# The LSTM's gate products moved ahead of its last context rows, and unused products added in idle times of five other stages

## The diff under test

In the block ahead of the LSTM's steps the products of the gates come first on TensorE, and those of the last context rows, which wait for VectorE's clearing of three banks, follow them. `same_place`, the weights of the unused products, is made in the first block, so that the first cross-attention can have such products too. Unused products are added: in both cross-attentions 5 ahead of the first scores, 6 ahead of the first transposes and 6 ahead of the last tile's output; 10 ahead of the transposes of the norm that ends the first cross-attention (`busy=4`); 11 more where the second mixture waits for its tokens to come back; 13 more in the last route. In the rope self-attention 13 stand ahead of the wait for the second half of the queries, where 6 stood behind it.

```diff
@@ self_attention, TensorE
                 if rope:
                     pe.wait_ge(S["k_rotated"], 2)
                     queries(1)
+                    pe.wait_ge(S["act_values"], 1)
+                    pe.wait_ge(S["dve_values"], 1)
+                    stay_busy(env, 13, SUMS[0])
                     pe.wait_ge(S["q_ready"], 2)
...
-                stay_busy(env, 6 if rope or qk_rope else 2, TURNED[0])
+                stay_busy(env, 6 if qk_rope else 2, TURNED[0])
                 scores(2)
@@ cross_attention, TensorE
                 keys_values(0)
+                stay_busy(env, 5, 4)
                 scores(0)
                 keys_values(1)
+                stay_busy(env, 6, 4)
                 for k in range(BATCH):
...
+                stay_busy(env, 6, bank_of(0, VALUE))
                 tile_out(TILES - 1)
@@ route, TensorE
-                    stay_busy(env, 14, 5)
+                    stay_busy(env, 14 if capacity is not None else 27, 5)
@@ scattered_experts, TensorE
-                    stay_busy(env, 18, SPARE)
+                    stay_busy(env, 29, SPARE)
                     for i in range(3):
                         pe.wait_ge(fetched[i], LOADED)
                         stay_busy(env, 5, SPARE)
@@ context_lstm, TensorE
-                pe.wait_ge(S["cleared"], 1)
-                for j in range(4):
-                    last = nc.tensor.matmul(PS[32 * j:32 * j + 8, CTX, 0:D], ctxT[:, 8 * j:8 * j + 8, KEYS - 1],
-                                            w("oc"), start=True, stop=True)
-                last.then_inc(S["last_rows_done"], 1)
                 for i in range(4):
                     for half in range(2):
                         n = 2 * i + half
...
                                          ).then_inc(S["gx_done"], 1)
+                pe.wait_ge(S["cleared"], 1)
+                for j in range(4):
+                    last = nc.tensor.matmul(PS[32 * j:32 * j + 8, CTX, 0:D], ctxT[:, 8 * j:8 * j + 8, KEYS - 1],
+                                            w("oc"), start=True, stop=True)
+                last.then_inc(S["last_rows_done"], 1)
@@ the first block, VectorE (and taken out of the first cross-attention's on_vector)
                 dve.wait_ge(x_loaded, 3 * LOADED)
+                nc.vector.tensor_copy(env.same_place[:, :].rearrange("p (b q) -> p b q", q=SEQ),
+                                      over(env.c("fold"), 1, [P, PER_TILE, SEQ]))
@@ level0
                 cross_attention(env, "L0x_", X, ctx_flat, qT, 16, 16 ** -0.5, True,
-                                lambda t: Norm(env, t, X, zT, pieces=LAST_ALONE), Early())
+                                lambda t: Norm(env, t, X, zT, pieces=LAST_ALONE, busy=4), Early())
```

More of the change, by code:

```diff
@@ L2456, in on_vector @@
                                       over(env.c("block_of"), 1, [P, 16 * TILES, 4]))
-                nc.vector.tensor_copy(env.same_place[:, :].rearrange("p (b q) -> p b q", q=SEQ),
-                                      over(env.c("fold"), 1, [P, PER_TILE, SEQ]))
                 nc.vector.tensor_copy(env.later[:, :], env.c("causal"))
```

## The computation

```python
x = x + _L0_xattn_ref(_layernorm(x), ctx, ctx, ...)   # 8 heads of 16 over the 257 context rows
x = x + _L0_attn_ref(...);  x = x + _L0_ffn_ref(...)
x = x + _L1_xattn_ref(_layernorm(x), ctx, ...)        # 16 heads of 8 over the context
x = x + _L1_attn_ref(...);  x = x + _L1_ffn_ref(...)  # mixture of 16 experts
x = x + _L2_xattn_ref(_layernorm(x), ctx, ...)        # LSTM with attention to the context
x = x + _L2_attn_ref(...);  x = x + _L2_ffn_ref(...)  # mixture of 8 experts
x = x + _L3_xattn_ref(_layernorm(x), ctx, ctx, mask, ...)
x = x + _L3_attn_ref(...)                             # 16 heads, causal, with rope
x = x + _L3_ffn_ref(...)                              # best two of 8 experts

def _L2_xattn_ref(x, context, W_ih, W_hh, b_ih, b_hh, Wq, Wout, b_out):
    def attend(h):
        q = h @ Wq.T
        alpha = softmax(einsum('bc,bsc->bs', q, context))
        ctx = einsum('bs,bsc->bc', alpha, context)
        return tanh(concatenate([ctx, h], -1) @ Wout.T + b_out)
    def step(carry, x_t):
        h, c, attn = carry
        gates = concatenate([x_t, attn], -1) @ W_ih.T + b_ih + h @ W_hh.T + b_hh
        i, f, g, o = split(gates, 4, axis=-1)
        c = sigmoid(f) * c + sigmoid(i) * tanh(g)
        h = sigmoid(o) * tanh(c)
        out = attend(h)
        return (h, c, out), out
    return scan(step, (h0, h0, h0), xs)               # 32 steps

def _L3_attn_ref(x, Wq, Wk, Wv, Wo):
    q, k, v = (heads(einsum('bsd,ed->bse', x, W)) for W in (Wq, Wk, Wv))
    q, k = apply_rope(q, positions), apply_rope(k, positions)
    att = softmax(where(causal, einsum('bhqd,bhkd->bhqk', q, k) * scale, -inf))
    return einsum('bsd,ed->bse', joined(einsum('bhqk,bhkd->bhqd', att, v)), Wo)
```

## The kernel as it stood

| | before |
|---|---|
| device time, median of 3 runs (lowest to highest) | 1304.86 us (1304.23 to 1306.16) |
| the profiled execution: its time, its span | 1306.89 us, 1305.1 us |
| TensorE's matmuls busy | 1126.5 us, 86% of the span |
| VectorE, ScalarE, GpSimd busy | 682.3, 465.6, 168.2 us |
| mean granted clock of TensorE over the span | 0.944 |

### One profiled run, no edit

How to read it: one execution, slowest core, us unless ns; L and a number is a source line. 1 busy time by engine, 2 the same in 40 slices (tenths; PEclk the granted TensorE clock), 3 DMA queues, 4 the chain that set the end, 5 groups by cost and what they waited for, 6 DMA issues and landing times. The chain is left out here.

```text
span 1305.1 us, 40621 instructions
## 1 busy us (share of the span) xinstructions
PE 1126.5 (86%) x17609; PEld 795.5 (61%) x17634; DVE 682.3 (52%) x2090; ACT 465.6 (36%) x1259; POOL 168.2 (13%) x242
## 2 busy tenths in 40 slices
PE   5998887998987799789989999999877789878799
PEld 3776655676655689556555555555555569445466
DVE  3676656888867643433333333333466563356433
ACT  2444364666636334531121121121234313124233
POOL 3112101111100054100000000000001045200000
PEclk8999989999988999899999999999998889887889
DMA  9000000000000035100000000000004013100011
GB/s 377 2 2 1 1 3 1 2 2 3 2 2 2 11 111 168 37 3 3 3 3 3 4 3 3 3 3 4 3 3 108 25 50 93 54 2 2 2 40 40
DMA packets 13840, 38.59 MB, mean 30 GB/s; under 512 B 3345, under 2 KB 7441, under 8 KB 13154
## 3 DMA queue, kind: packets, MB, share of 16 engines
q1 hardware_dynamic: 11618, 33.92, 8.3%
q0 software_dynamic: 2048, 2.12, 0.5%
HBM read 31.27 MB, written 4.76 MB: 28 GB/s over the span
## 5 line engine op out<-in xcount | busy, mean ns | idle before, releaser
L2179 PE MATMUL banks<-scored_ctxT,h_spread 128*8 128x257 f32 x2048 | 123.7, 381 | 14.2 <-DVE h_spread L2302 14.2
L478 POOL TENSOR_TENSOR rstd<-var_eps,constants 128x4 f32<-128x4 f32 (+3 forms) x29 | 30.4, 1049 | 731.6 <-DVE var_eps L447 731.6
L2191 PE MATMUL banks<-projected_ctx,probsT_spread 128*8 128x128 f32 x4096 | 124.3, 273 | 0.0
L1079 ACT ACTIVATE probs<-banks,minus_top 128x257 f32<-128x257 f32 x192 | 88.8, 473 | 85.3 <-DVE minus_top L1113 85.3
L2191 PEld LDWEIGHTS banks<-projected_ctx,probsT_spread 128*8 128x8 f32 x4096 | 102.0, 89 | 19.8 <-DVE probsT_spread L2273 10.7
L2179 PEld LDWEIGHTS banks<-scored_ctxT,h_spread 128*8 128x8 f32 x2048 | 49.6, 89 | 87.8 <-DVE h_spread L2302 40.7
L1023 PE MATMUL banks<-constants,probs 128*86 128x128 f32 x576 | 85.8, 285 | 4.6 <-ACT probs L1079 4.6
L2256 ACT ACTIVATE probs<-banks,minus_top 128x257 f32<-128x257 f32 x64 | 30.5, 477 | 146.8 <-DVE minus_top L2278 146.8
L1113 DVE TENSOR_REDUCE minus_top<-banks 128x2 f32<-128x514 f32 x96 | 63.4, 687 | 29.0 <-PE banks L1014 28.8
L249 PE MATMUL banks<-constants,same_place 128*128 128x512 bf16 x234 | 67.1, 438 | 12.2 <-DMA slot_of<-by_token_L2f_ 3.4
L1023 PEld LDWEIGHTS banks<-constants,probs 128*86 128x86 f32 x576 | 62.8, 126 | 16.1 <-ACT probs L1079 13.6
(11 more groups left out here) (354 smaller groups left out, 2227.3 us busy)
## 6 DMA issues: line engine op xcount, KB each, us to landing
expert<-L1f_experts_dram SPq DMA_DIRECT2D x16, 514.0 KB, 3.8
ctxT<-ctxT_dram SPq DMA_DIRECT2D x1, 4112.0 KB, 15.2
expert<-L2f_experts_dram SPq DMA_DIRECT2D x8, 514.0 KB, 3.5
ctx_rows<-ctx_rows_dram SPq DMA_DIRECT2D x8, 480.0 KB
weights<-weights_dram SPq DMA_DIRECT2D x1, 3809.0 KB, 23.7
expert<-L3f_experts_dram SPq DMA_DIRECT2D x8, 257.0 KB, 2.7
by_token_L1f_<-zeros SPq DMA_DIRECT2D x1, 1024.0 KB, 22.1
by_token_L2f_<-zeros SPq DMA_DIRECT2D x1, 1024.0 KB, 24.0
```

Source lines behind the costliest of these rows:

```text
L1079: nc.scalar.activation(probs[k % 2][:, c, 0:KEYS], PS[:, bank_of(k, c), 0:KEYS], ACT.Exp, bias=ntop[k % 2][:, c:c + 1], accum_out=total[k ...
L2179: last = nc.tensor.matmul(PS[32 * j:32 * j + 8, SCORES[x], 0:KEYS], hbd[:, j, HALF * x + i, :], keysT[:, 8 * j + HALF * x + i, :], start=i ...
L2191: last = nc.tensor.matmul(PS[32 * j:32 * j + 8, CTX, 0:D], pT[x][:, c, j, i, :], rows[:, 8 * j + HALF * x + i, c, :], start=x + i + c == 0 ...
```

## Timing with the edit

Faster: a run takes 0.8% less time than it did.

The changed kernel takes 1293.0 us (median of 20 runs, 1285.3 to 1303.5), the kernel before beside it 1304.8 (20 runs, 1294.2 to 1308.9). The ratio is 0.992, with a 95% interval of 0.9896 to 0.9945: 10.4 us less, between 7.2 and 13.6. The profiled executions differ by more, 1305.1 against 1287.9 us of span, so a part of that 17.2 us is the chance of one execution.

The account below looks back on a forecast made before the run. Where the change acts, TensorE bounds the path, waiting or working at its lower clock behind waits. Terms 3.9 + 4 + 2.5 + 3.5 + 1 = 14.9 us, taken as 12.5: 1292.4 us, between 1286.5 and 1299.5.

Parts of the forecast that it names:

- The LSTM's block: Ahead of the LSTM's steps: the first gate product starts 4.07 us late; products and copies behind it move up about 3.9 us.
- The rope attention: Rope self-attention: thirteen products fill the wait, 2.0 us go at once, perhaps 2 more by the clock, softmax permitting: 4.
- The first cross-attention: Low clock at its start and behind its end loses 2.9 and 4.0 us; 2.0 and 1.5 counted as regained.
- The second cross-attention and the second mixture's end: Filled waits in these two stretches give about 1.0 us together, an estimate.
- The last route: 3.35 us idle are filled; transposes and first expert products at full clock should give about 2.5 us.
- The other side, a clock that stays low: Whole kernel: some 80 added products at 0.41 us each cost 33 us, ending about 1316 us; chance of slower 0.03.
- the allowance: Whole kernel: sum of 14.9 us taken as 12.5, since VectorE will bound some stretches once the clock is up.

## Afterwards

### Why the prediction was right, and which of its terms were not

The forecast was 1292.4 us, between 1286.5 and 1299.5; measured were 1293.0, a ratio of 0.992 (0.9896 to 0.9945).

**The main cause.** With waits filled, TensorE spends less time at the lower of its two clock levels. The LSTM's first products, which no longer wait for VectorE's clearing, save some 3 us besides, and the products added in the last route and at the second mixture's end cost some 2 of them again. A run's time at half of the clock is twice the missing share of its mean granted clock times its length. It fell from 133.5 us (mean of the 49 runs of the kernel before that were timed beside the experiments, clock 0.9487) to 108.4 us (20 runs of the changed kernel, clock 0.9581). The runs of one kernel show what goes with this: those of before lie on a line (correlation -0.94) on which 0.001 more of mean clock, 2.6 us less at half of it, goes with 0.79 us less time. At the changed kernel's mean clock this line gives 1293.7 us, and the mean of its runs is 1293.3: nothing is left of the gain that does not go with the clock. The 20 runs of before that were timed beside the changed kernel have no clock on record; their mean of 1303.7 us would lie at a clock of 0.945 on the line, and by that estimate the clock stands for about 10 of the 10.4 us. That the clock is the cause, and does not only go along, is shown in the rope stage, where the same code took 45.3 us at a mean clock of 0.81 and 40.4 at 1.00.

Each kernel's runs lie on a line of their own. Taken at a clock of 0.95, the kernel before takes 1300.1 us, the one with the cross-attentions' products alone 1300.0, the one with the rope attention's alone 1300.0, and so does the one with only the late products of the rope attention taken out. So far as lines through 10 or 12 runs can tell (within some 1.5 us), the first two of these three are faster only by having more of the full clock (0.9534 and 0.9513 in the mean). The one with the LSTM's order alone takes 1297.3 at the same clock, the one with the products of the last route and the mixture's end 1301.7. The Trainium skill, page "TensorE: Matmul & The Clock Gate", section "Terms", puts the penalty at the throttled time times one half; for the 25.1 us that is an estimate of 12.5 us. The slope of the runs of before is smaller than that rule's, 0.30 us for each us at half clock, and it is 0.34 to 0.50 in the shorter series of the other kernels; that part of the time at half clock lies where other engines set the pace is the likely reason, and was not tested.

**The LSTM's block, 3.9 us predicted: right.** The forecast took 4.07 us by which the first gate product started late, and said that the copies behind it move along. Alone the move measured 0.9964 (0.9944 to 0.9985), 4.7 us of 1302.0, and the block took 11.2 us instead of 15.6. The products and the copies kept their pace, so the whole of the earlier start arrived. The last rows' products and VectorE's copy of them now come at the end and hold nothing up visibly: in the changed kernel's trace VectorE has copied them 0.9 us before the steps begin, and ScalarE's last copy, at 547.57 us with the steps' first product at 547.88, is the block's last work.

**The rope attention, 4 predicted (2 by order, 2 by clock): right in sum, and the clock's part larger in the traces.** The stage took 45.3 us before, 43.5 with four of the six late products only taken out, 39.3 and 39.8 with the thirteen early ones. Taken out, the products free 1.8 us, but the scores still take 1.96 us; with the wait filled they take 1.15. But the old form of the stage came to 40.4 us in one of four traces, where the clock stayed up by chance, so that the mean gain is 4.5 us (44.1 less 39.6) and not 5.7, and with the clock up the order is worth no more than 1.1 us in these traces. The whole kernel with this part alone measured 0.9982 (0.9958 to 1.0006), which allows for 5.5 us less as for 0.8 more.

**The first cross-attention, 3.5 predicted (2.0 at its start and 1.5 behind its end): the first part too small, nothing shown behind the end, the sum right by luck.** From first to last product it takes 136.6 and 136.7 us with the products; without them 142.4, 142.4, 139.4, 139.4 and 136.9. The mean gain is 3.4. Behind the end the ten products ahead of the norm keep TensorE's own path full: the next stage's first product starts 6.5 us after the first output product of the last tile in the changed kernel, 6.3 before. Up to the second cross-attention, both forms take 58.2 to 58.4 us in the mean, so what the clock gives the first projections there is not seen at the stage's end.

**The second cross-attention and the second mixture's end, 1 predicted together: too small for the first, too large for the second.** The second cross-attention takes 143.3 us in both traces with products and 145.0 to 148.8 without (mean 146.0): 2.7 less. At the mixture's end nothing moved, 19.2 us against 19.1, since the transposes there wait for VectorE's normalising and not for TensorE.

**The last route, 2.5 predicted: this term fell.** With the products of the last route and the mixture's end alone, the kernel measured 1.0018 (0.9998 to 1.0039). The step that failed is that one filled wait keeps the clock up behind it. Two more idle times follow, 1.96 us between the blocks and 1.60 us behind VectorE's addition, and the products of the biases took 3.75 us with 27 products as with 14. And where TensorE was slow already, the added products themselves came last: in the changed kernel's trace the 27 took 7.36 us, and the gates, finished by VectorE at 1218.15 us, were transposed from 1218.87, 0.7 us late:

```profile
1217.93 0.22 DVE L1719 SCALAR_TENSOR_TENSOR gates<-probs,stats 128x64 f32<-128x64 f32 x1
1221.86 2.02 PE L1763 MATMUL banks<-weights,gatesT 8*128 8x128 f32 x16 [1.96 <-PEq L232]
```

In that same execution the products of the biases did run fast (2.02 us, the second line), but then the first expert's weights were the last to arrive, as the chain of waits of the changed kernel shows (start us, us, what):

```profile
1221.82 3.56 DMA expert<-L3f_experts_dram
1225.38 0.13 issue
1225.51 6.68 PE banks L1781 x8
```

They are asked for only when the block begins, so faster products ahead of them could not have brought the whole gain either.

**The other side, a clock that stays low (1316 us): not so.** Its mechanism exists (the 0.7 us by which the slow products held up the gates in the last route), but from 20 to 40 us and in the rope stage's scores the clock stayed up in each of the two traces that have these products.

**The sum.** Mean stage gains of 3.6 (LSTM), 3.4 and 2.7 (cross-attentions) and 4.5 (rope) make 14.2 us, against 10.4 measured (7.2 to 13.6). The three parts timed alone give 0.9964 x 0.9967 x 0.9982 = 0.991; with the fourth, the 1.0018 of the last route and the mixture's end, it is 0.993, and 0.992 was measured, so within these intervals nothing of the total is left over. What makes the total smaller than the stage gains is likely the cost of the added products where the clock is low all the same: at a clock of 0.95 the changed kernel takes 1302.2 us on its own line, and the one with the products of the last route and the mixture's end alone 1301.7, both above the 1300.1 of before. That is read off lines and was not tried. The forecast took 2.4 us off in advance for stages that VectorE would bound; the runs show no such stage but the mixture's end. So the total came out near 12.5 partly by luck: the last route gave nothing instead of 2.5, the second cross-attention more than its share of 1, and the allowance was made for another reason than the one that took it.

### What to carry to other kernels

An unused product belongs in front of a wait, sized to end when the wait ends; behind the wait it costs its own time at the slower clock. Here it paid where TensorE's real work followed at once, and not where further idle times followed or where another engine or a load came last. A product that needs nothing from the others should not stand behind one that waits: that order alone gave as much as any of the fills (a ratio of 0.9964, against 0.9967 for the cross-attentions' fills), and the block was short in both traces that have it.

### What the runs showed of the hardware

The clock's falls are not fixed by the program. With the same idle times of 1.62 and about 1.85 us at the start of the first cross-attention the mean granted clock from 20 to 40 us was 0.74, 0.74, 0.83, 0.83 and 1.00 in the five traces whose kernels have the same code there, and behind the same 2.83 us of idle time in the rope stage the scores took 1.96 us in one trace and 1.15 in another. No long idle time was needed: in the kernel before the clock was 1.00 from 19 to 22 us and 0.54 from 22 to 24, where TensorE had been idle for 1.39 us and then for 1.62. Runs of one kernel spread accordingly, from 1285.3 us at a mean clock of 0.964 to 1303.5 at 0.950 for the changed kernel. The Trainium skill, "TensorE: Matmul & The Clock Gate", Part 1, says that the default is the throttled state, which activity releases, and that one and the same kernel has a different number of slow products from run to run until its clock is up. That it varies agrees with these rows, though here it does so in the middle of the kernel. So a fill does not buy a fixed time: in the two stretches above no fall was seen with it, in two traces each, while in the last route the clock fell all the same. And a single trace of before and after (17.2 us here) can show over half as much again as the change is worth.
